# Down-projection two tiles behind, gate bias on GpSimd, spans in two products

**Profiler page.** One profiled execution on the slowest core, in us unless ns is written; L12 is line 12 of the kernel. 1 busy time (PEld: TensorE's weight loads), 2 busy tenths in 40 slices (PEclk: granted clock), 3 DMA queues, 4 the chain that ended last, 5 costly groups with the idle time before them and its releaser, 6 DMA issues.

```text
span 516.3 us, 11676 instructions
## 1 busy us (share of the span) xinstructions
PE 392.3 (76%) x3037; PEld 273.5 (53%) x3037; DVE 336.9 (65%) x806; ACT 278.4 (54%) x608; POOL 290.0 (56%) x328
## 2 busy tenths in 40 slices
PE   0533247757898989989898989999898989886642
PEld 0422222322676676757666676667576766653321
DVE  8996787667664646556574746566565746456985
ACT  0756235442647484655657474755557474744342
POOL 5638877774416455371836455472727364566972
PEclk9955555688899999999999999999999999998965
DMA  5877111332201111111111111111110110004537
GB/s 155 254 194 102 37 55 53 102 116 79 59 17 32 43 37 43 32 44 39 38 37 37 38 38 47 29 44 36 38 48 28 48 33 27 22 23 148 192 105 222
DMA packets 49853, 35.77 MB, mean 69 GB/s; under 512 B 6729, under 2 KB 45266, under 8 KB 49794
## 3 DMA queue, kind: packets, MB, share of 16 engines
q1 hardware_dynamic: 44834, 24.77, 18.5%
q0 software_dynamic: 4960, 10.27, 6.5%
HBM read 16.87 MB, written 18.14 MB: 68 GB/s over the span
## 4 chain that ended last, share of the span: by engine, by line
PE 55%; issue 13%; DVE 9%; POOL 9%; ACT 8%; SPq 5%; DMA 1%; ACTq 0%; POOLq 0%; DVEq 0%
PE y_ps L1221 16%; PE state_ps L1151 9%; PE h_ps L1211 4%; POOL slots L417 3%; PE h_ps L1213 3%; PE h_ps L1212 3%; PE turn_ps L1194 3%; SPq L267 2%; ACT L522 2%; SPq L268 2%; PE misc_ps L1088 2%; PE misc_ps L1089 2%; PE misc_ps L1090 2%; PE misc_ps L1160 2%; PE misc_ps L1128 2%
## 5 line engine op out<-in xcount | busy, mean ns | idle before, releaser
L437 POOL DMA_INDIRECT mixed<-silu,slot x91 | 89.4, 982 | 155.7 <-DVE silu L956 143.0
L1221 PE MATMUL y_ps<-w_sb,h_act 128*128 x728 | 102.4, 284 | 7.3 <-ACT h_act L560 7.2
L1221 PEld LDWEIGHTS y_ps<-w_sb,h_act 128*128 128x128 f32 x728 | 89.2, 193 | 10.5 <-issue 8.8
L946 DVE SCALAR_TENSOR_TENSOR mix<-y_ps,slot,ya 128x128 f32<-128x128 f32 x91 | 31.9, 350 | 87.1 <-ACT ya L565 87.1
L417 POOL DMA_INDIRECT slots<-row,place_u x64 | 64.5, 1008 | 30.8 <-issue 19.0
L560 ACT ACTIVATE h_act<-h_ps 128x512 f32<-128x512 f32 x91 | 54.4, 598 | 48.8 <-PE h_ps L1213 48.7
L1211 PE MATMUL h_ps<-slot_t,w_hi 128*128 128x128 f16 x364 | 71.5, 221 | 3.5 <-issue 1.6
L1151 PE MATMUL state_ps<-kv,tri 128*128 128x512 f32 x120 | 67.2, 643 | 7.7 <-DVE qs L887 6.4
L499 ACT ACTIVATE proj<-misc_ps 128x448 f32<-128x448 f32 x64 | 34.5, 541 | 70.6 <-PE misc_ps L1128 69.0
L1213 PE MATMUL h_ps<-slot_t,w_lo 128*128 128x128 f16 x364 | 71.0, 219 | 0.0
L1212 PE MATMUL h_ps<-slot_t,w_hi 128*128 128x128 f16 x364 | 70.9, 219 | 0.0
(11 more groups left out here) (270 smaller groups left out, 788.7 us busy)
## 6 DMA issues: line engine op xcount, KB each, us to landing
slot<-slots SPq DMA_DIRECT2D x91, 65.5 KB, 1.9
xs<-in_L_attn_inputs_dram SPq DMA_DIRECT2D x32, 128.0 KB, 2.6
out_dram<-xs SPq DMA_DIRECT2D x32, 128.0 KB, 2.0
slots<-pad SPq DMA_DIRECT2D x55, 65.5 KB, 2.7
back<-mixed SPq DMA_DIRECT2D x7, 256.0 KB, 3.0
mixed<-silu,slot POOLq DMA_INDIRECT x91, 2.3
w_raw<-in_L_ffn_w_dram SPq DMA_DIRECT2D x1, 1024.0 KB, 6.8
w_sb<-in_L_ffn_w_dram SPq DMA_DIRECT2D x2, 512.0 KB, 8.9
```

Of the source, the lines that this page charges most:

```text
L437: pool.indirect_dma_start(mixed[:, :], bass.IndirectOffsetOnAxis(slot[u % RING][:, TOKEN:TOKEN + 1].bitcast(U32), 0), silu[u // 2 % SILU][ ...
L1221: m = pe.matmul(y_ps[u % 2][:, i * P:(i + 1) * P], h_act[u % 3][:, (2 * i + f) * P:(2 * i + f + 1) * P], w2_sb[f][:, bass.ds(experts[u][i] ...
```

**Old kernel.**

| | before |
|---|---|
| time, median of 3 (us) | 518.1 (517.49 to 518.8) |
| time of the profiled execution (us) | 518.75 |
| span in its profile (us) | 516.3 |
| TensorE busy in 200 to 300 us | 92.21 us |
| VectorE, ScalarE, GpSimd busy there | 60.65, 58.33, 48.63 us |
| granted TensorE clock there | 1.00 of 2.4 GHz |
| TensorE busy in 440 to 516 us | 46.44 us of 76 |
| mean of a GpSimd outer product, 128x512 | 1,140 ns |

**Computes.**

```python
xn = layernorm(x)
q, k, kg, v = heads(xn @ Wq), heads(xn @ Wk * SCALE), heads(xn @ Wg1 @ Wg2), heads(xn @ Wv)
gate = silu(xn @ Wg + bg)                    # bg: the gate bias
log_gate = log_sigmoid(kg) / 16
state = state * exp(log_gate) + k * v        # token after token
o = headnorm(q . state)
s = gate * o @ Wo
h = gelu(xn @ w1[e]);  y = h @ w2[e]         # for the two best experts e of a token
g = silu(weight_a * y_a + weight_b * y_b)
out = x + s * g
```

**Change tried.** The down-projection of a tile follows its up-projection by two slots instead of one, and all that comes after it moves back one slot. The gate bias is no longer a product of TensorE with a row of ones: the bias is loaded to all partitions, and GpSimd (for the first blocks VectorE) adds it to the projected tile in SBUF. The span of the decay takes two products over 128 columns instead of four over 64. The expert numbers of the next tile are read between up and down in slots 0, 6 and 7, and after the state product in slot 1. The transposes of slot 1 move to the end of slot 0's up-projection, and the table load in slot 6 to a place ahead of the weighing of the down-projection's result.

```diff
+        def add_bias(eng, b):
+            wait(eng, proj_copied, 4 * b + 4)
+            wait(eng, bg_added, b)
+            z = proj[b % 2][:, :, CO:CO + P]
+            eng.tensor_tensor(z, z, bg_all[:, :].rearrange("p (a n) -> p a n", a=1).broadcast_to([P, TILES, P]),
+                              ALU.add).then_inc(bg_added, 1)
...
# GpSimd
-                    u = units(k, e, -4)
+                    u = units(k, e, -5)
                     if u is not None:
                         send_back(u)
...
+                    if k == FAR and e == 6:
+                        add_bias(pool, k + 1)
...
                     if LENT <= k < blocks and e == 7:
                         outer(pool, k, 1)
+                    if LENT <= k < FAR and e == 7:
+                        add_bias(pool, k + 1)
...
# ScalarE
-                    if units(k, e, -1) is not None:
-                        weigh_first(units(k, e, -1))
-                    u = units(k, e, -2)
-                    if u is not None and (u % 2 == 1 or u == SLOTS - 1):
+                    u = units(k, e, -3)
+                    if u is not None and (u % 2 == 1 or u == SLOTS - 1) and e == 6:
+                        silu_tanh(u // 2)
+                    if e == 6 and k < FAR:
+                        act.preload_act_table_set("natural_log_exp_and_others")
+                    if units(k, e, -2) is not None:
+                        weigh_first(units(k, e, -2))
+                    u = units(k, e, -3)
+                    if u is not None and (u % 2 == 1 or u == SLOTS - 1) and e != 6:
                         silu_tanh(u // 2)
...
-                    if e == 0:
+                    if k == 1 and e == 0:
+                        gate_tanh(0)
+                    if 1 <= k and e == 2:
                         gate_tanh(k)
...
# VectorE
-                    if units(k, e, -1) is not None:
-                        add_second(units(k, e, -1))
-                    u = units(k, e, -3)
+                    if units(k, e, -2) is not None:
+                        add_second(units(k, e, -2))
+                    u = units(k, e, -4)
                     if u is not None and (u % 2 == 1 or u == SLOTS - 1):
                         silu_of(u // 2)
...
# TensorE
-                three(dst[:, 0:CR], xt[n][:, 0, c], xt[n][:, 1, c], wall_hi[:, 0:CR], wall_lo[:, 0:CR], stop=False)
-                pe.matmul(dst[:, CO:CO + P], ones_two[:, :], bg_two[:, :], start=False, stop=True).then_inc(proj_done, 1)
+                three(dst[:, 0:CR], xt[n][:, 0, c], xt[n][:, 1, c], wall_hi[:, 0:CR], wall_lo[:, 0:CR]).then_inc(proj_done, 1)
...
-                for s in range(2):
-                    dst = misc_ps[0][s * KW:(s + 1) * KW, TILES * KW:TILES * KW + 1]
-                    pe.matmul(dst, log_g[:, s, :], late_half[:, :], start=True, stop=False)
-                    i = pe.matmul(dst, log_g[:, 2 + s, :], early_half[:, :], start=False, stop=True)
-                i.then_inc(decay_done, 1)
+
+                dst = misc_ps[0][:, TILES * KW:TILES * KW + 1]
+                pe.matmul(dst, log_g[:, 0:2, :].rearrange("p t k -> p (t k)"), late_half[:, :], start=True, stop=False)
+                pe.matmul(dst, log_g[:, 2:4, :].rearrange("p t k -> p (t k)"), early_half[:, :], start=False,
+                          stop=True).then_inc(decay_done, 1)
...
-                    if u is not None and u % 2 == 0:
+                    if u is not None and u % 2 == 0 and e != 1:
                         turn_slots(u // 2)
                     if units(k, e, 0) is not None:
                         up(units(k, e, 0))
+                    u = units(k, 1, 3)
+                    if u is not None and u % 2 == 0 and e == 0:
+
+                        turn_slots(u // 2)
                     if 2 <= k and e == 7:
                         out_proj(k - 2, misc_ps[1])
-                    if units(k, e, -1) is not None:
-                        down(units(k, e, -1))
-                    if units(k, e, 1) is not None:
+                    if units(k, e, 1) is not None and e in (0, 6, 7):
+                        read_experts(units(k, e, 1))
+                    if units(k, e, -2) is not None:
+                        down(units(k, e, -2))
+                    if units(k, e, 1) is not None and e in (2, 3, 4, 5):
                         read_experts(units(k, e, 1))
...
+                    if units(k, e, 1) is not None and e == 1:
+                        read_experts(units(k, e, 1))
```

More of the change, by code:

```diff
@@ L90, in gla_moe_kernel @@
         ones16, late_half, early_half = sb("ones16", [P, P], F16), sb("late_half", [P, 1]), sb("early_half", [P, 1])
-        bg_two, ones_two = sb("bg_two", [2, P], F16), sb("ones_two", [2, P], F16)
+        bg_all = sb("bg_all", [P, P])
         minus_half = sb("minus_half", [P, GT])
@@ L112, in gla_moe_kernel @@
             wg1_in, wg2_in, router_in = eb("wg1_in", [P, 16]), eb("wg2_in", [16, KW]), eb("router_in", [EXPERTS, P])
-            wg1_t, vmean, bg_row = eb("wg1_t", [16, P]), eb("vmean", [P, HEADS]), eb("bg_row", [1, P])
+            wg1_t, vmean = eb("wg1_t", [16, P]), eb("vmean", [P, HEADS])
             first_half = eb("first_half", [P, P])
-            bg_hi, bg_lo = eb("bg_hi", [1, P], F16), eb("bg_lo", [1, P], F16)
             stats = eb("stats", [P, NT, 6])
@@ L164, in gla_moe_kernel @@
             sem("consts"), sem("pad_made"), sem("tokens_made"), sem("w1_high"), sem("w1_split"))
-        wprep, wprep_pe, split_done, bg_split = sem("wprep"), sem("wprep_pe"), sem("split_done"), sem("bg_split")
-        bias_ready = sem("bias_ready")
+        wprep, wprep_pe, split_done, bg_added = sem("wprep"), sem("wprep_pe"), sem("split_done"), sem("bg_added")
         ln_step, rstd_done, shift_done, xn_done, xn_pool, stats_done = (
@@ L201, in gla_moe_kernel @@
         PAIRS_OF_SLOTS = (SLOTS + 1) // 2
-        CONSTS = 45
+        CONSTS = 44
         def wait(eng, s, value):
@@ L249, in _ @@
                              (router_in[:, :], router_w), (wo[:, :], Wo),
-                             (bg_row[:, :], bg.rearrange("(a n) -> a n", a=1))):
+                             (bg_all[:, :], bg.rearrange("(a n) -> a n", a=1).broadcast_to([P, P]))):
                 sp.dma_start(dst, src).then_inc(w_small, 16)
@@ L257, in _ @@
                              w2[:, f * P:(f + 1) * P, :].rearrange("e p d -> p e d")).then_inc(w2_loaded, 16)
-            sp.wait_ge(bg_split, 2)
-            sp.dma_start(bg_two[0:1, :], bg_hi[:, :]).then_inc(bias_ready, 16)
-            sp.dma_start(bg_two[1:2, :], bg_lo[:, :]).then_inc(bias_ready, 16)
             sp.wait_ge(pad_made, 2)
@@ L345, in _ @@
             for m, v in ((ident, 0.0), (tri, 1.0), (first_half, 1.0), (same_head[:, 0, :], 1.0), (same_head[:, 1, :], 1.0),
-                         (minus_half, -0.5), (ones_two, 1.0), (ones16, 1.0), (before, 1.0), (upto, 1.0),
+                         (minus_half, -0.5), (ones16, 1.0), (before, 1.0), (upto, 1.0),
                          (step_a, 0.0), (step_b, 1.0 * P), (late_half, 1.0)):
@@ L438, in send_back @@
                                         silu[u // 2 % SILU][:, u % 2, :], None).then_inc(mixed_out[u % RING], 16)
+            pool.wait_ge(w_small, 16 * 9)
             for k in range(FAR + 1):
                 for e in range(8):
-                    u = units(k, e, -4)
+                    u = units(k, e, -5)
                     if u is not None:
@@ L521, in exponentials @@
             def exponentials(m, b, n):
-                act.preload_act_table_set("natural_log_exp_and_others")
                 if b is not None:
@@ L535, in gate_tanh @@
             def gate_tanh(b):
-                wait(act, proj_copied, 4 * b + 4)
+                wait(act, bg_added, b + 1)
                 wait(act, gate_done, b)
@@ L676, in split_small @@
                 dve.tensor_scalar(wall[:, CK:CK + KW], wall[:, CK:CK + KW], DK ** -0.5, None, ALU.mult).then_inc(wprep, 1)
-                dve.tensor_copy(bg_hi[:, :], bg_row[:, :]).then_inc(bg_split, 1)
                 dve.wait_ge(consts, CONSTS)
@@ L685, in split_small @@
                                          scalar=-1.0 / DV, in1=vv, op0=ALU.mult, op1=ALU.add).then_inc(wprep, 1)
-                dve.wait_ge(bg_split, 1)
-                dve.tensor_tensor(bg_lo[:, :], bg_row[:, :], bg_hi[:, :], ALU.subtract).then_inc(bg_split, 1)
                 dve.tensor_tensor(decay_sum[:, :], tri[:, :], first_half[:, :], ALU.subtract).then_inc(wprep, 1)
@@ L908, in gate_silu @@
             def gate_silu(b):
+                wait(dve, bg_added, b + 1)
                 wait(dve, gate_t_done, b + 1)
@@ L1037, in _ @@
                         log_gate(k)
-                    if e == 3:
+                    if k == 1 and e == 0:
+                        gate_silu(0)
+                    if 1 <= k <= LENT and e == 0:
+                        add_bias(dve, k)
+                    if 1 <= k and e == 3:
                         gate_silu(k)
@@ L1045, in _ @@
```

(7 more changed lines are left out.)

**Predicted.** TensorE was taken to set the pace of the middle; savings of 2.1 us a step, 24 us in all, less a fourth and 3 us for the end, left about 15 to 18 us: 502 us, range 490 to 512.

**Effect.** Faster: a run takes 4.2% less time than it did.

The changed kernel takes 497.13 us (median, 494.78 to 498.81) against 518.45 us (517.49 to 519.31) for the kernel before, measured beside it: a ratio of 0.9578, 95% interval 0.9551 to 0.9604, or 21.3 us less. The span of the profiled execution went from 516.3 to 494.3 us.

A forecast was written before the change was run, and what follows sets the result against it.

The forecast's parts named there:

- Bias products, 0.8 us a step, and span products, 0.2 us: On TensorE each step: four bias products go, 0.15 to 0.25 us each, and two of four small span products.
- A down-projection two tiles behind waits for no ScalarE, 0.6 us a step: TensorE's idle time for the gelu where ScalarE changes tables mid-step, 6.0 us in 9.3 steps, goes.
- A third of the issue time, 0.5 us a step: Of TensorE's 1.5 us a step idle behind expert-number reads after a down-projection, a third goes; the rest only moves.
- A fourth taken off because waits in series hide one another: Deduction of a fourth from the 24 us that the four TensorE savings sum to.
- 3 us lost at the end: At the end, tiles go back one slot later and GpSimd, carrying the chain, has another bias addition: 3 us lost.
- The way to a slower time, TensorE waiting for the state products because of GpSimd's addition: Each step, GpSimd's early bias addition and longer tile lag make TensorE wait: 521 to 536 us; slower had chance 0.10.

**Why the prediction was right.**

The forecast was 502 us, from 490 to 512, and faster; measured were 497.13 us. The main cause of the outcome is that TensorE, which sets the pace of the middle of the kernel, lost work and slow issue. About half is the products taken from it: moved alone they gave 11.7 us, and the whole change without them took 507.18 us, 10.0 us more. The other half comes from two parts that mostly stand in for each other: the new places where the expert numbers are read, and the down-projection two tiles behind its up-projection instead of one (the lag). With the products alone the kernel took 507.32 us; with the lag besides 500.7, with the new places besides 499.15, with both 497.13. Alone, the new places gave 12.3 us and the lag 5.0, and both together without the products 11.8.

- **Bias products, 0.8 us a step, and span products, 0.2 us: right, a little small.** They measure 0.25 us for each of four bias products and 0.18 us for the spans, 1.18 us a step. The step shows the same, 1.20 us, when the products are put back into the changed kernel, and 1.40 us when they are taken from the kernel before.
- **A down-projection two tiles behind waits for no ScalarE, 0.6 us a step: right, also in the whole change, though the profile's names say otherwise.** With the lag alone the wait vanished and the step fell by 0.66 us. In the whole change the profile puts 8.4 us between 150 and 420 us down to the gelu, where it was 6.0. But the gelu that it names is that of a later tile. TensorE's timeline after, with the first product of three up-projections and the down-projection of the first of them:

```profile
418.43 0.22 PE L1229 MATMUL h_ps<-slot_t,w_hi 128*128 128x128 f16 x1
...
420.87 0.22 PE L1229 MATMUL h_ps<-slot_t,w_hi 128*128 128x128 f16 x1
...
424.04 0.22 PE L1229 MATMUL h_ps<-slot_t,w_hi 128*128 128x128 f16 x1
...
426.01 1.15 PE L1239 MATMUL y_ps<-w_sb,h_act 128*128 x8 [1.14 <-ACT h_act L566]
```

  ScalarE's timeline over the same time, with the gelus of the first and of the second:

```profile
419.30 0.60 ACT L566 ACTIVATE h_act<-h_ps 128x512 f32<-128x512 f32 x1 [0.71 <-PE h_ps L1231]
...
420.22 1.28 ACT L593 ACT_TABLE_LOAD   x1
...
423.66 1.28 ACT L619 ACT_TABLE_LOAD   x1
424.95 0.60 ACT L566 ACTIVATE h_act<-h_ps 128x512 f32<-128x512 f32 x1
```

  The gelu that the down-projection at 426.01 us needs had ended at 419.90 us. What stands in the gap are the reads. TensorE's own queue, 424.2 to 426.1 us (count, then shortest, median and longest in ns, then first and last start in us):

```profile
L1218 PEldq TENSOR_LOAD <-expert_at x2: 302/304/306, 424.5 to 425.2; - x2
...
L1218 PEldq SEQ_ASSERT  x2: 18/18/18, 425.1 to 425.7; - x2
```

  Two numbers are read one after the other, from 424.5 to 425.75 us, and the down-projection starts 0.26 us later. So the lag did what was forecast, and its time was filled by reading. That is why it adds little once the reads are moved: 0.17 us a step beside the products and the new places, where it gave 0.84 beside the products alone.
- **A third of the issue time, 0.5 us a step: the step that went wrong in its mechanism.** The forecast took this from idle rows, which stand behind the reading of expert numbers, and counted on a third less of them. They grew: 15.5 us were put down to issue before (1.65 us a step, 1.3 us of it ahead of up-projections), and after the change 19.1 us ahead of the down-projections alone are behind reads (1.87 us a step). What the new places gave is pace: twelve products that start over 0.62 us instead of 0.83 where a read stood ahead of them, and down-projections 0.39 us a step shorter, start to start. Moved alone, that made the step 1.05 us shorter with the idle time unchanged (21.4 against 21.3 us in the same window). The forecast counted idle rows only, and the busy column hid the slow issue. That this gain, less the longer reading, comes near the 0.5 us forecast (2.37 us a step, less 1.18 for the products and 0.64 for the wait of 6.0 us in 9.4 steps, leave 0.55) is luck.
- **A fourth taken off because waits in series hide one another: the idea holds, but not for this sum.** Moved alone, products, lag and reads gave 1.40, 0.66 and 1.05 us a step, 3.11 in all, and together 2.37, a fourth less. But the forecast's terms, 2.1 us a step, were already near what the parts give together. The eleven steps gave 26.0 us, where the sum said 24 before the deduction; the deduction of 6 us is most of the distance to the measured time.
- **3 us lost at the end: right.** The end takes 4.2 us more, 3.7 us with the lag alone and 2.4 us with the products alone. In the chain of waits after, GpSimd's last bias addition stands right in it, between its sending back of a tile and its next product, which waits for ScalarE's exponentials:

```profile
443.85 0.95 POOL mixed L439
...
444.83 1.27 POOL proj L325
446.10 2.74 issue
...
448.88 0.72 POOL k_dec L309
```

  ScalarE's timeline shows that those exponentials waited for the addition, by way of the tanh and the table load ahead of them:

```profile
446.14 0.63 ACT L544 ACTIVATE gate_t<-proj 128x512 f32<-128x512 f32 x1 [2.70 <-POOL proj L325]
446.78 1.28 ACT L616 ACT_TABLE_LOAD   x1
```

  In the first 40 us of the end TensorE's granted clock was also a little lower than before (0.95 and 0.76 in its halves, against 0.97 and 0.84), so not all of the 4.2 us need be the addition's and the lag's.
- **The way to a slower time, TensorE waiting for the state products because of GpSimd's addition: not shown.** The profile puts 3.8 us of waiting ahead of the state products in 150 to 420 us down to VectorE, about 0.4 us a step, where they waited next to nothing before. In these gaps VectorE and the reading of expert numbers end within 0.1 us of each other. The kernel with products and new places but without the lag, where VectorE had been done for over 0.9 us, has as much of it (4.3 us in 160 to 420 us, put down to issue), so the reading alone is enough to make this wait.

**What to carry to other kernels.**

Where one engine is busy nine tenths of the time, look at the starts of its short instructions and not only at its idle rows: here slow issue counted as busy, and a kernel became 12.3 us faster with its idle time unchanged. A wait's name is that of the last event, not always of the one that is needed: count which tile the engine waits for, and what its own queue does meanwhile, before a cure is put down as failed. Here reading registers cost least where the engine had a wait ahead of it anyway or long instructions behind it, and most ahead of a run of short ones. Two cures of one stretch do not add, so undo each by itself before both are kept: a lag of two tiles made the end 3.7 us longer and, once the reads were moved, gave the steps only 0.1 to 0.2 us.

**What the runs showed of the hardware.**

Two instructions of GpSimd in a row can hold up one of VectorE until it takes five times its own length. VectorE's product that finishes a pair of tiles took 412 ns at best and 415 ns in the median after the change, but up to 2,264 ns once in a step. VectorE's timeline after:

```profile
429.59 2.25 DVE L969 SCALAR_TENSOR_TENSOR silu<-mix_t,mix 128x256 f32<-128x256 f32 x1
431.76 0.47 DVE L884 SCALAR_TENSOR_TENSOR past<-misc_ps,span_dec,same_head 128x256 f32<-128x256 f32 x1
```

GpSimd's timeline over the same time:

```profile
429.26 1.07 POOL L302 TENSOR_TENSOR kv<-k_dec,proj 128x512 f32<-128x512 f32 x1
430.29 1.26 POOL L325 TENSOR_TENSOR proj<-proj,bg_all 128x512 f32<-128x512 f32 x1
431.72 1.01 POOL L439 DMA_INDIRECT mixed<-silu,slot  x1 [0.16 <-issue]
```

It starts while GpSimd makes an outer product, and ends 0.29 us after the end of the bias addition that follows (431.55 us), so most of its own work of 0.41 us came only then. Its mean over 150 to 420 us is 842 ns after and 502 ns before. In the kernels that have the addition but not the lag it is 500 and 498 ns; in the two that have the lag but not the addition it is 500 and 508 ns, and the longest is 0.90 us, held by the outer product alone; with lag and addition but the reads in their old places it is 839 ns. So it takes both: the lag brings VectorE's product into this stretch, and the addition lengthens it.

The Trainium skill, "SBUF — State Buffer", section "SBUF: two separate sides", says that VectorE and GpSimd share a pair of ports to SBUF, that it is an exclusive lock held for a whole instruction, and that a VectorE operation with two SBUF inputs meets a GpSimd operation there that reads SBUF. The rows above agree: both inputs of this product are in SBUF, and it was held through two GpSimd instructions, about 1.8 us. The section does not say what happens between two such instructions in a row; in these rows VectorE did not get in between them.

Reading two numbers into TensorE's registers took 1.25 us of its queue (two loads of about 0.30 us each, with 0.15 us of register work and gaps behind each; 424.5 to 425.75 us after the change). Between 160 and 420 us, up to 1.17 us of such a reading showed as idle time of TensorE ahead of a down-projection.
